# Product-key FFN unrolled with more slack between engines, its first norm moved into the setup block, and the decay attention's output merged into its heads' block

### Which function is being tuned?

```python
x = x + 0.5 * _L0_ffn_ref(_layernorm(x), ...)      # product keys
x = x + _L0_attn_ref(_layernorm(x), ...)           # favor attention
x = x + 0.5 * _L0_ffn_ref(_layernorm(x), ...)      # product keys again
...
# _L0_ffn_ref, HEADS 8, K 16, NUM_KEYS 32
inv = rsqrt(mean(x * x) + EPS); x_norm = x * inv * norm_w
q = (x_norm @ wq).reshape(B, T, HEADS, 2, DIM_KEY)
sim = einsum('bthpd,hkpd->pbthk', q, keys)
s1, i1 = top_k(sim[0], K); s2, i2 = top_k(sim[1], K)
final_scores, pk = top_k(all pairwise sums of s1 and s2, K)
hidden = gelu(einsum('btd,bthkd->bthk', x_norm, expert_down[final_idx])) * relu(final_scores)
out = einsum('bthk,bthkd->btd', hidden, expert_up[final_idx])
```

### What does the change do?

1. **Product keys, steady tile.** The loops over tiles are unrolled. POOL's copy `take` is gone, TensorE reads `k.xnT`. `parts`, `best`, `not_best` and `cand` have two buffers. VectorE's choice is spread otherwise: top of tile i+1 at h 0 and 1, best of tile i+2 at h 2 and 3, `leave_top_out` of i+1 at h 4 and 5, the rest in two halves at h 6 and 7. The threshold is made for four heads at a time. TensorE's, ScalarE's and POOL's orders follow. Two memsets are dropped.
2. **Heads.** The first FFN's norm runs in the setup block, ahead of the scalings there; the pick matrix waits for the norm's shift. In both FFNs the first projection follows the first group's transposes, and VectorE makes a part of the first tile's candidates.
3. **Tails.** The last pair and the last weights are VectorE's, in part in halves. VectorE also measures the new x tiles there, so that the next norm does not.
4. **Decay.** `decay_output` is gone; its work is at the end of the block of `decay_heads`. The weights are loaded once the turned rows are made, into buffers that are free by then, and two gates are projected ahead of the last two attentions. Four gate banks are in use in place of two. The sigmoid is 0.5 (1 + tanh) with the factor in the scale. After each group x is added to and measured.

The core of the diff (the parts of the product keys that set the order, the setup, and the decay's output):

```diff
@@ class ProductKeys
+        self.normed = n_ = Norm(k, ctx, RMS_EPS)
...
+            @block.scalar
+            def _(act):
+                n_.scales(act)
+
             @block.gpsimd
             def _(pool):
+
+                pool.wait_ge(n_.affine.sem, n_.affine.at(1))
                 for at in range(0, P, PK_K):
...
             @block.vector
             def _(dve):
+                n_.vector(dve)
 
                 dve.wait_ge(loaded.sem, loaded.at(80))
@@ product_key_ffn, POOL
+            split_low(0)
+            add_first_candidates()
+            for i in range(NT):
+                if i >= 1:
                     pair(i - 1, 3)
+                if i + 1 < NT:
+                    split_low(i + 1)
+                if i == 0:
+                    add_candidates(1)
                 pair(i, 0)
+                if 1 <= i < NT - 1:
+                    weight(i - 1)
                 pair(i, 1)
+                if i + 2 < NT:
+                    add_candidates(i + 2)
                 pair(i, 2)
+                if i >= 2:
+                    add(i - 2)
@@ product_key_ffn, TensorE
                     if h == 0:
+                        if 2 <= i < NT:
+                            multiply(i - 2, (6, 7))
+                        if i + 2 < NT:
+                            project(i + 2)
+                    if h == 1 and i >= 1:
+                        combine_pair(i - 1, 2)
+                    if h == 2 and i >= 1:
+                        combine_pair(i - 1, 3)
+                    if h == 3 and i + 1 < NT:
+                        turn(i + 1, 0)
+                        turn(i + 1, 1)
                     if h == 4:
                         combine_pair(i, 0)
                     if h == 5:
+                        if i >= 1:
                             multiply(i - 1, (0, 1))
+                        hide(i, 0)
                     if h == 6:
+                        combine_pair(i, 1)
+                        if i >= 1:
+                            multiply(i - 1, (2, 3))
                     if h == 7:
+                        if i >= 1:
+                            multiply(i - 1, (4, 5))
+                        hide(i, 1)
@@ product_key_ffn, ScalarE
+                    if h + 2 < PK_H:
+                        read_sums(i, h + 2)
+                    elif i + 1 < NT:
+                        read_sums(i + 1, h + 2 - PK_H)
+                    if h == 0:
+                        if i >= 1:
+                            read_least(i, 1)
+                        if i + 2 < NT:
+                            read_sims(i + 2)
...
+                    if h == 6 and i + 2 < NT:
+                        mark_below(i + 2)
+                    if h == 7:
+                        if i + 1 < NT:
+                            read_least(i + 1, 0)
+                        read_hidden(i, 1)
@@ product_key_ffn, VectorE, after the last mask
+            nc.vector.drain()
+            nc.vector.tensor_tensor(chosen[:, PK_H - 2, :], chosen[:, PK_H - 2, :], chosen[:, PK_H - 1, :],
+                                    ALU.add).then_inc(last_paired.sem, 1)
+            measure_added(range(NT // 2))
+            weigh(NT - 1, 0)
+            weigh(NT - 1, 1)
+            measure_added(range(NT // 2, NT - 2))
+            measure_added(range(NT - 2, NT - 1))
+            measure_added(range(NT - 1, NT))
+    k.measured = True
@@ decay_heads, TensorE, around the last attentions
+                if n + 1 == NU:
+
+                    pe.wait_ge(wg_low_ready.sem, wg_low_ready.at(1))
+                    pe.wait_ge(scaled.sem, scaled.at(NU))
+                    project_gates(0)
+                    pe.wait_ge(k_tok_out.sem, k_tok_out.at(NU))
+                    project_gates(1)
...
+            for m in range(SLOTS):
+                project_out(m)
+                if m + AHEAD < SLOTS:
+                    project_gates(m + AHEAD)
```

More of the change, by code:

```diff
@@ L498, in _ @@
-            take(0, 0)
-            take(1, 1)
-            split_low(0, 0)
-            add_candidates(0, 0)
-            split_low(1, 1)
-            pool.wait_ge(n_.copied.sem, n_.copied.at(NG))
-            period(0, 0, first=True)
-            period(1, 1, second_tile=True)
-            with pool.Fori(0, NT // 2 - 2) as j:
-                for i, odd in ((2 * j + 2, 0), (2 * j + 3, 1)):
-                    period(i, odd)
-            period(NT - 2, 0, ahead=False)
-            period(NT - 1, 1, last=True, ahead=False)
@@ L693, in read_product @@
                     act.wait_ge(added.sem, added.at(i - 1))
-                nc.scalar.mul(halved[:, odd, :], low_ps[:, 0:P], 0.5).then_inc(product_out.sem, 1)
-            def period(i, odd, first=False, second_tile=False, last=False, ahead=True):
+                nc.scalar.mul(halved[:, i % 2, :], low_ps[:, 0:P], 0.5).then_inc(product_out.sem, 1)
+            if not scaled_before:
+                n_.scales(act)
+            n_.copy_turned(act, 0)
+            read_sims(0)
+            for g in range(1, NG):
+                n_.copy_turned(act, g)
@@ L796, in period @@
+            find_best(0, range(PK_H))
+            add_first_candidates()
+            find_top(0, range(PK_H))
+            leave_top_out(0, LOWER)
+            leave_top_out(0, UPPER)
+            find_rest(LOWER)
+            find_rest(UPPER)
+            for i in range(NT):
                 for h in range(PK_H):
-                    mask(i, odd, h)
-                    if last:
+                    mask(i, h)
+                    if i == NT - 1 and h == 3:
+                        weigh(NT - 2, None)
+                    if i + 1 == NT:
@@ L3140, in _ @@
             measure_heads(NU - 1)
+            normalise_heads()
+            for m in range(SLOTS):
+                gate_heads(m)
+                if m >= NP and m % NP == 1:
+                    add(m // NP - 1)
+            add(NG - 1)
+    k.measured = True
     n_.passed()
@@ L3143, in decay_heads @@
     qk_loaded.passed(16)
+    out_loaded.passed(80)
+    for sig in (wg_high_ready, wg_low_ready, moments, means, var_ready, std_ready):
+        sig.passed(1)
+    added.passed(NG)
+    for sig in (gates_ps, gates, gated, out):
+        sig.passed(NG * NP)
     for sig in (x_high, x_low, rows_ps):
```

696 lines of the change are left out of this document (328 added, 368 removed).

### What did one profiled run look like?

One profiled execution on the slowest core, in us unless ns is written; L12 is line 12 of the kernel. 1 busy time (PEld: TensorE's weight loads), 2 busy tenths in 40 slices (PEclk: granted clock), 3 DMA queues, 4 the chain that ended last, 5 costly groups with the idle time before them and its releaser, 6 DMA issues. The chain is left out here.

```text
span 2303.5 us, 37372 instructions
## 1 busy us (share of the span) xinstructions
PE 1838.3 (80%) x11736; PEld 1434.4 (62%) x11767; DVE 1659.2 (72%) x4357; ACT 1156.1 (50%) x2156; POOL 1076.7 (47%) x950
## 2 busy tenths in 40 slices
PE   4777767967777689957997997889974589997945
PEld 3666654745666567736775885667862467776724
DVE  4888865868888687666777776667766656775675
ACT  3777744237777565524555553335542156665321
POOL 3899971239999755502554661004641321111013
PEclk8999989979999889977997998999996789999877
DMA  3000000000000034305432440005420000000000
GB/s 120 1 0 0 0 8 5 3 1 1 0 0 0 1 97 119 98 5 133 129 112 61 133 123 29 1 0 122 125 80 0 24 5 1 2 2 20 1 1 18
DMA packets 57147, 90.99 MB, mean 40 GB/s; under 512 B 8664, under 2 KB 19736, under 8 KB 56880
## 3 DMA queue, kind: packets, MB, share of 16 engines
q1 hardware_dynamic: 57008, 89.25, 13.8%
HBM read 87.34 MB, written 1.88 MB: 39 GB/s over the span
## 5 line engine op out<-in xcount | busy, mean ns | idle before, releaser
L1025 POOL TENSOR_TENSOR unit_hid_low<-unit_hid,unit_hid_high 128x512 fp32r<-128x512 f32 x272 | 352.7, 1297 | 279.0 <-ACT unit_hid_high L1201 279.0
L790 DVE SCALAR_TENSOR_TENSOR pk_chosen<-bank,pk_least,pk_sums 128x1024 f32<-128x1024 f32 x256 | 324.5, 1277 | 41.9 <-issue 14.4
L670 ACT COPY pk_sums<-bank 128x1024 f32<-128x1024 f32 x256 | 259.2, 1013 | 161.1 <-PE bank L559 160.6
L465 POOL TENSOR_TENSOR pk_chosen<-pk_chosen 128x1024 f32<-128x1024 f32 x128 | 302.8, 2378 | 2.6 <-DVE pk_chosen L790 2.3
L559 PE MATMUL bank<-pk_pick,pk_sim_both 128*128 128x512 f32 x512 | 190.4, 454 | 133.0 <-DVE pk_chosen L790 131.9
L1082 PE MATMUL bank<-unit_x_high,units_high 128*128 128x512 f32 x544 | 222.0, 408 | 20.6 <-ACT unit_gact L1194 8.3
L1083 PE MATMUL bank<-unit_x_low,units_high 128*128 128x512 f32 x544 | 216.9, 399 | 0.0
L1084 PE MATMUL bank<-unit_x_high,units_low 128*128 128x512 f32 x544 | 216.8, 399 | 0.0
L1201 ACT CAST unit_hid_high<-unit_hid 128x512 fp32r<-128x512 f32 x272 | 166.8, 613 | 60.5 <-DVE unit_hid L1351 31.5
L559 PEld LDWEIGHTS bank<-pk_pick,pk_sim_both 128*128 128x128 f32 x512 | 79.5, 195 | 188.2 <-DVE pk_chosen L790 179.1
L1194 ACT ACTIVATE unit_gact<-bank,units_small 128x512 f32<-128x512 f32 x136 | 93.7, 689 | 103.8 <-PE bank L1084 101.8
(11 more groups left out here) (396 smaller groups left out, 4439.6 us busy)
## 6 DMA issues: line engine op xcount, KB each, us to landing
unit_comb<-comb_dram SPq DMA_DIRECT2D x136, 256.0 KB, 3.3
unit_comb<-comb_dram SPq DMA_DIRECT2D x272, 128.0 KB, 3.1
raw<-in_geglu_units SPq DMA_DIRECT2D x3, 774.0 KB, 6.9
raw<-in_swiglu_units SPq DMA_DIRECT2D x3, 768.0 KB, 9.4
dh_w<-in_de_w SPq DMA_DIRECT2D x1, 1024.0 KB, 6.1
out_x<-x_res SPq DMA_DIRECT2D x1, 1024.0 KB, 5.1
raw<-in_geglu_units SPq DMA_DIRECT2D x1, 967.5 KB, 10.5
raw<-in_swiglu_units SPq DMA_DIRECT2D x1, 960.0 KB, 11.7
```

The lines of the kernel that those rows point to most:

```text
L465: nc.gpsimd.tensor_tensor(chosen[:, 2 * c, :], chosen[:, 2 * c, :], chosen[:, 2 * c + 1, :], ALU.add).then_inc(paired.sem, 1)
L670: nc.scalar.copy(sums_sb[:, b, :].rearrange("p (e n) -> p e n", e=2), sums_ps[:, 2 * b:2 * b + 2, :]).then_inc(sums_out.sem, 1)
L790: nc.vector.scalar_tensor_tensor(chosen[:, h, :].rearrange("p (e n) -> p e n", e=2), sums_ps[:, 2 * b:2 * b + 2, :], least2[:, odd, h:h + ...
L1025: nc.gpsimd.tensor_tensor(hid_low[:, i % HB, :], hid[:, i % HB, :], hid_high[:, i % HB, :].bitcast(FP32), ALU.subtract).then_inc(hidden.se ...
```

### How fast was the old version?

| | |
|---|---|
| median of three runs | 2298.82 us (2298.7 to 2304.89) |
| the profiled execution | 2305.25 us, span of the core 2303.5 us |
| mean granted TensorE clock | 0.914 |
| busy, share of the span | PE 80%, DVE 72%, ACT 50%, POOL 47% |
| masks, L790 | 256, 324.5 us busy, mean 1277 ns |
| pair additions, L465 | 128, 302.8 us busy, mean 2378 ns |
| queue that loads instructions (q8) | 73 packets, 1.20 MB, 0.2% of the DMA engines' time |

### Faster or slower?

Run time went down by 1.7%.

| | before | with the change |
|---|---|---|
| median, runs of the first comparison | 2300.8 us (2298.7 to 2304.89, 4 runs) | 2262.68 us (2260.9 to 2263.6, 4 runs) |
| median, second comparison | 2305.04 us (2297.38 to 2309.06, 9 runs) | 2258.39 us (2256.23 to 2263.2, 5 runs) |
| ratio of the means with its 95% interval | | 0.9831 (0.9814 to 0.9848), then 0.9808 (0.9788 to 0.9827) |
| the profiled execution | 2305.25 us | 2260.9 us, span 2259.2, clock 0.922 |

The changed kernel is 1.7 to 1.9% faster. The forecast was 2255 in 2225 to 2276. One execution of the kernel before in a later group fell in a slower state (2399.25 us, granted clock 0.795) and is left out of every figure.

A forecast was written before the change was run, and what follows sets the result against it. No engine was taken as full: POOL and VectorE were near it in the product-key masks, waiting on each other. Terms -10.6-8.7-7.9-17.0 = -44.2 from 2305.25 give 2261, shifted to the median as 2255 us, range 2225 to 2276.

The forecast's parts named there:

- a period of 16.05+1.4 = 17.45: Product-key steady tile: VectorE's 16.05 plus 1.4 waiting for ScalarE's least value behind the second sums' copy; 17.72 before.
- POOL's floor: Product-key steady tile: with the copy of x dropped, POOL's work allows no period below about 16.5 us.
- Rival A: Steady tile: the new ScalarE wait costs nothing, the period falls to 16.5, 25 us less, 2230; chance 0.2.
- First and last tiles: Product-key masks: first tile 18.8 us (17.7 before), last 14.4, being 13.2 plus 1.2 for a multiplication moved to VectorE.
- -5.3 for each FFN: Product-key masks: 276.1 us against 281.45 in the first FFN, the same gain taken for both, -10.6 in all.
- the first matmul behind the norm (350.26) waits for the weights too: Favor's start after the first FFN: the last weight lands at 349.8, so a shorter tail gains little, -2.0 and 0.4.
- I take +5.1: Head of the first FFN: POOL's pick matrix blocks VectorE's scalings, costing 5.1 of the 10.1 gained, leaving -5.0.
- VectorE sets the pace: Decay output's 32 slots: VectorE at 1.42 each plus 2.1 per group, 51.7 us against 59.52, so -7.8.
- 1.4 for two gate projections: Decay output: gates put ahead of the last attentions cost 1.4 within the 3.5 left of TensorE's 10.55 idle.
- I apply the difference to the median: Final sum: the -44.2 us, reckoned from the profiled 2305.25, is taken off the runs' median 2298.82, giving 2255.
- B: Steady tile: a ring of waits through POOL, ScalarE and TensorE sets a period of 18.1, 17 more, 2272; chance 0.2.
- C: Masks' stage: TensorE's clock falls to its lower level, mean below 0.73, period 19.1, kernel over 0.3% slower; chance 0.04.

The follow-up runs named there:

- after_again: The changed kernel itself, unaltered, run once more beside more runs of the kernel before; median 2258.39 us against 2305.04.
- least_first: Changed kernel with ScalarE reading the lower heads' threshold ahead of the copy of the next tile's second sums; 2238.21 us (0.9709).
- decay_only: Only the decay part of the change, with the product keys of the kernel before; 2289.68 us, 15.4 below before (0.9937).
- gates_late: Changed kernel with the first two gate projections behind the last attention, not ahead of the last two; 2260.31 us.

### Why was the prediction right, and where it was not?

The sum was made against the profiled execution: 2305.25 less 44.2 is 2261.1, and the profiled execution after took 2260.9. So close an agreement is in part luck: after_again's profiled execution took 2256.23, and several parts are off in opposite directions. Part by part, from the two traces:

| part | forecast | measured |
|---|---|---|
| head, first FFN | -5.0 | -5.9 (46.94 to 41.03) |
| masks, first FFN | -5.3 | -4.6 (281.45 to 276.81) |
| tail to favor's first matmul | -2.4 | -2.8 (21.87 to 19.06) |
| favor itself | 0 | +0.9 (143.12 to 144.06) |
| head, second FFN | -3.7 | -3.9 (15.91 to 12.06) |
| masks, second FFN | -5.3 | -2.8 (279.07 to 276.31) |
| tail and norm, second FFN | -5.5 | -6.5 (17.24 to 10.74) |
| experts to last statistic | +1.4 | +0.2 |
| last statistic to first slot | -8.5 | -9.0 (14.04 to 5.06) |
| slots | -7.8 | -7.5 (59.52 to 52.06) |
| last slot to root | -2.1 | -1.8 (7.11 to 5.27) |
| the rest | 0 | -0.7 |

- **Steady tile.** In "a period of 16.05+1.4 = 17.45" both terms hold, against 17.25 measured: the wait is 1.24, VectorE's own part 16.0. The chain named is the one in the trace, and moving one line takes the wait away.
- **POOL's floor** "at about 16.5" measured 16.56 busy, and 16.69 as a period when nothing else held. Rival A was the right limit, at the wrong time: it is what the change leaves on the table, 20 us.
- **Unrolling** "at nothing" held: in least_first, unrolled alike, the masks of 12 tiles wait for 0.1 us in all.
- **First and last tiles.** 18.8 measured 19.23; the last was mis-sized, 16.6 for 14.4. I priced VectorE's extra multiplication at its duration, not the wait for the copy ahead of it, nor the clock behind TensorE's idle time. At a clock of 1.00 it took 14.90; the other 1.7 are the clock's.
- **"-5.3 for each FFN"** failed for the second. I took the first FFN's 281.45 for both without reading the second's row; it was 279.07. The first FFN's row was itself unusual: in its last tile the granted clock fell, and that tile took 15.61, the second FFN's 13.84:

```profile
312.79:328.39 15.60, 13.93 (x88) 12.17 (x88) 10.25 (x8) 9.08 (x11) 10.43 (x5) 0.87 0.00 1
774.53:788.36 13.83, 12.05 (x87) 10.48 (x88) 10.24 (x9) 9.08 (x11) 10.49 (x6) 1.00 0.00 1
```

Both FFNs of decay_only, which has the same product keys, take 279.1 to 279.4.
- **Favor's start.** That "the first matmul behind the norm (350.26) waits for the weights too" was misread, since it followed the transposes, and "lands 5.2 later" was the slow case: the last load landed after 5.2 and 5.4 in the profiled executions of the pair, after 3.5 to 3.9 in the twelve others. -2.4 against -2.8 agrees by chance; after_again gives -4.8.
- **The lock.** "I take +5.1" for the pick matrix beside the scalings: taking it away brought 4.5. The Trainium skill (SBUF — State Buffer, Who interferes with whom) calls the shared pair an exclusive lock that only some of VectorE's operations need. This agrees with 3.19 for the bn_stats beside the additions and 9.80 for the scalings, which take 3.15 by themselves.
- **Table load.** 1.28 with the root at its end (2154.33, 2155.62); the drain of about 1380 ns by the Trainium skill (ScalarE: Activation LUTs, What ACT_TABLE_LOAD costs) does not show: in gates_late ScalarE's activation ahead of the load ends at 2092.35, the load starts at 2092.36 and the root at 2093.66.
- **Decay slots.** "VectorE sets the pace" is the step that failed: 51.7 forecast and 52.06 measured agree by chance. TensorE has 1.59 per slot, VectorE alone 1.29 and not 1.42, and the run without measuring moved the stretch by 1.0 (2.2 at equal clocks), not 6.3. I had priced VectorE's work per slot and left TensorE's unpriced. Ten other traces of the same slots took 52.5 to 53.8.
- **"1.4 for two gate projections"** on the path: they are there (the statistic comes 1.4 earlier without them), but the run that moves them gained 0.2. The row from the experts to the last statistic can't tell a term of 1.4, as it scatters by 6.
- **2255 for the median.** The step that failed is "I apply the difference to the median" of three runs. Four later groups put before at 2303.5 to 2305.4; had I left the sum at the profiled execution, 2261, it would have been within 3 us of both medians.
- **Rivals.** B: VectorE and POOL never formed the ring at 18. C: the granted clock in the steady tiles was 1.00; in the profiled execution it fell to 0.50 only in the last tile of each FFN, where TensorE had idled.

Favor's +0.9 is no effect of the change: over the fourteen traces that stretch takes 142.1 to 146.2. Open are what makes the stretch from the experts to the decay scatter, and why every other tile of one FFN takes 17.60 in some executions.

### What carries over to other kernels?

When slack is added between engines, read each engine's order once more for an instruction that got behind one it need not wait for: here the place of one small activation was worth 20.2 us, against 46.6 for the whole change. Price every engine's work per slot, not only that of the one which you believe paces it. Where POOL and VectorE both work, ask which of VectorE's operations the other stops; give POOL's long work the time in which VectorE does reductions or reads PSUM (beside a POOL that is busy 96% of the time the masks kept their 1.27 and the searches their 0.24). And before a stretch of one trace is taken as a base, look at its granted clock and at a second execution.

### What was not expected of the hardware?

- POOL stops even tiny operations of VectorE: a tensor_scalar of 128x16 took 1.44 beside a memset of 1.38 at the start of favor (327.77), and 0.17 in the kernel before. bn_stats and bn_aggr of the same engine were not touched.
- In the last tile of the first FFN, with 3.78 us of idle time on TensorE, the granted clock was 0.50 for some 6 us and two pairs of matmuls took 1.22 and 1.20 in place of 0.73, though the steady stage ran at 1.00. The fourteen traces hold 28 such tails. Sixteen have an idle time of 3.77 to 3.84, and in fifteen of them the clock fell to 0.50; twelve have none over 1.5, and in one of them (the first FFN of the kernel before) it fell. So the idle time goes with the drop, but neither always brings it nor is always needed.
- The same nine loads of favor had their last landing 3.5 to 3.9 us after its issue in twelve executions and 5.2 and 5.4 in two.
- Idle time called "issue" was a plain wait for another engine: 16.1 us of it vanished with one line moved on ScalarE.
